# The first attention of a fused kernel: another order on TensorE, loads asked for later, the residual added on GpSimd

**Profile.** How to read it: one execution, slowest core, us unless ns; L and a number is a source line. 1 busy time by engine, 2 the same in 40 slices (tenths; PEclk the granted TensorE clock), 3 DMA queues, 4 the chain that set the end, 5 groups by cost and what they waited for, 6 DMA issues and landing times.

```text
span 1865.8 us, 30018 instructions
## 1 busy us (share of the span) xinstructions
PE 1635.9 (88%) x10996; PEld 1269.7 (68%) x10996; DVE 1085.6 (58%) x1924; ACT 976.0 (52%) x1985; POOL 584.5 (31%) x478
## 2 busy tenths in 40 slices
PE   3666676887999999999999597599999999999898
PEld 1333333444888888888888254488888888888687
DVE  5654444534875444644444556666777777677454
ACT  1344444563553333433333565486787786677443
POOL 1321122211344543333333001344444354434000
PEclk7677766677999999999999698799999999999799
DMA  8544434223444343434340000433533433432210
GB/s 228 162 137 138 127 107 134 79 81 116 119 111 122 99 119 94 114 99 119 104 114 22 10 4 2 139 119 123 187 110 123 136 111 117 147 108 74 80 46 24
DMA packets 110898, 196.27 MB, mean 105 GB/s; under 512 B 14792, under 2 KB 58636, under 8 KB 110240
## 3 DMA queue, kind: packets, MB, share of 16 engines
q1 hardware_dynamic: 110752, 194.34, 35.0%
HBM read 161.35 MB, written 32.02 MB: 104 GB/s over the span
## 4 chain that ended last, share of the span: by engine, by line
PE 74%; DVE 9%; DMA 5%; issue 4%; ACT 4%; SPq 2%; POOL 1%; POOLq 0%; DVEq 0%; ACTq 0%
PE bank L68 16%; PE bank L70 16%; PE bank L69 16%; PE bank L298 4%; PE bank L340 4%; PE bank L1823 3%; PE bank L1791 3%; DMA a_qs<-a_mrow 3%; DVE a_negmax L505 2%; PE bank L1813 1%; POOL e_hidden L1041 1%; SPq L202 1%; PE bank L1323 1%; PE bank L1322 1%; PE bank L1342 1%
## 5 line engine op out<-in xcount | busy, mean ns | idle before, releaser
L1041 POOL TENSOR_TENSOR e_hidden<-e_gated,e_comb_wide 128x512 f32<-128x512 f32 x132 | 211.3, 1601 | 347.6 <-DVE e_gated L1006 331.9
L505 DVE TENSOR_REDUCE a_negmax<-bank 128x4 f32<-128x1024 f32 x128 | 155.7, 1224 | 165.8 <-PE bank L291 165.5
L881 ACT CAST e_hidden_hi<-e_hidden 128x512 fp32r<-128x512 f32 x132 | 82.1, 622 | 319.6 <-POOL e_hidden L1041 319.6
L999 DVE TENSOR_TENSOR e_hidden_lo<-e_hidden,e_hidden_hi 128x512 fp32r<-128x512 f32 x132 | 98.1, 744 | 212.3 <-ACT e_hidden_hi L881 212.3
L70 PE MATMUL bank<-e_x_hi,e_weights_lo 128*128 128x512 f32 (+1 forms) x528 | 210.0, 398 | 0.0
L68 PE MATMUL bank<-e_x_hi,e_weights_hi 128*128 128x512 f32 (+1 forms) x528 | 208.8, 395 | 0.7 <-ACT e_comb_rows L841 0.7
L69 PE MATMUL bank<-e_x_lo,e_weights_hi 128*128 128x512 f32 (+1 forms) x528 | 208.8, 395 | 0.0
L423 ACT ACTIVATE a_exp<-bank 128x512 f32<-128x512 f32 x256 | 138.9, 594 | 131.5 <-PE bank L298 130.5
L1902 ACT ACTIVATE b_turned<-bank,b_swap_bias 64x512 f32<-64x512 f32 x256 | 175.4, 685 | 43.5 <-PE bank L70 39.9
L2051 POOL TENSOR_TENSOR b_turned<-b_turned,b_rope_q 128x512 f32<-128x512 f32 x64 | 82.6, 1291 | 257.4 <-ACT b_turned L1902 257.4
L298 PE MATMUL bank<-a_qs,a_ks 26*128 26x256 f32 x512 | 103.7, 410 | 57.6 <-DMA a_qs<-a_mrow 54.9
(11 more groups left out here) (319 smaller groups left out, 4195.5 us busy)
## 6 DMA issues: line engine op xcount, KB each, us to landing
e_comb_wide<-e_combT SPq DMA_DIRECT2D x130, 256.0 KB, 4.1
e_raw<-in_e_weights SPq DMA_DIRECT2D x64, 384.0 KB, 4.6
b_qk_hi<-b_qk_parts SPq DMA_DIRECT2D x64, 256.0 KB, 2.7
b_qk_lo<-b_qk_parts SPq DMA_DIRECT2D x64, 256.0 KB, 3.0
b_qk_parts<-columns SPq DMA_DIRECT2D x32, 256.0 KB, 5.2
b_vw_hi<-b_v_parts SPq DMA_DIRECT2D x16, 512.0 KB, 3.8
b_vw_lo<-b_v_parts SPq DMA_DIRECT2D x16, 512.0 KB, 5.1
b_o_hi<-b_o_parts SPq DMA_DIRECT2D x64, 128.0 KB, 2.1
```

What stands on the lines that cost most here:

```text
L505: dve.tensor_reduce(m.negmax[b % 2][:, lane:lane + 2, h, :], k.psum[:, first:first + 2, :].rearrange("p s (q n) -> p s q n", q=2), AX.X, A ...
L999: dve.tensor_tensor(lo[0:rows, :], m.hidden[at % 2][0:rows, :], hi[0:rows, :].bitcast(F32), ALU.subtract).then_inc(s.hidden_lo)
L1041: pool.tensor_tensor(m.hidden[i][0:rows, :], m.gated[i][0:rows, :], m.comb_wide[u % E_RING][0:rows, chunk * BANK:(chunk + 1) * BANK], ALU. ...
```

**Starting point.**

| | before |
|---|---|
| median of 3 runs | 1869.09 us (1865.76 to 1871.97) |
| profiled execution | 1867.18 us, its span 1865.8 us |
| first attention in the span | scores from 34.6 us on, last products about 425 us |
| TensorE busy, whole span | 1635.9 us (88%) |
| VectorE, ScalarE, GpSimd busy | 1085.6, 976.0, 584.5 us |

**Task.**

```python
# x, ctx: (16, 128, 256), float32
q = split_heads(einsum('bsf,of->bso', layernorm(x).transpose(0, 2, 1), Wq) + bq)
k = split_heads(einsum('bsf,of->bso', ctx.transpose(0, 2, 1), Wk) + bk)
v = split_heads(einsum('bsf,of->bso', ctx.transpose(0, 2, 1), Wv) + bv)
attn = softmax(einsum('bhqd,bhkd->bhqk', q, k) / sqrt(128))
out = merge_heads(einsum('bhqk,bhkd->bhqd', attn, v))
x = x + tanh(g_xattn[0]) * (einsum('bsf,of->bso', out, Wo) + bo).transpose(0, 2, 1)
...  # experts, mLSTM and the block follow
```

**Modification.** On TensorE a step is taken apart: the scores for the maxima with one head's scores for the exponentials, then half of an earlier product with the values (or the turning back), then the other head's scores, then the other half. LEAD goes from 15 to 17. The turned features and the output projection use the bank of the sums in place of the bank of the turned sums. ScalarE scales the projection and adds its bias, and GpSimd adds it to the residual; before, VectorE did both from the bank, and GpSimd had added the bias ahead. Queries and keys are stored under semaphores of their own; a stack is asked for at step 3 of 16 in place of step 9, and projections and stores come later in the 16 steps. At the start the context of the later batches is loaded after the first two stacks. The diff, cut to its core:

```diff
-LEAD = 15
+LEAD = 17
...
     i, at = t // SPLIT_EVERY + 2, t % SPLIT_EVERY
-    return ({0: "q", 2: "k", 4: "v"}[at], i) if at in (0, 2, 4) and i < A_PAIRS else None
+    return ({8: "q", 10: "k", 12: "v"}[at], i) if at in (8, 10, 12) and i < A_PAIRS else None
...
+def turned_at(t):
+
+    b, at = divmod(t - TURN_AT, A_SLOTS)
+    return b if at == 0 and 0 <= b < NB else None
+
+
+def featured_at(u):
+
+    b, at = divmod(u - 11, A_SLOTS)
+    return b if at == 0 and 0 <= b < NB else None
+
+
+def projected_at(u):
+    b, at = divmod(u - 13, A_SLOTS)
+    return b if at == 0 and 0 <= b < NB else None
...
+        sp.wait_ge(s.q_low if kind == "q" else s.k_low, i + 1)
...
-        sp.wait_ge(ring["stored"][i % A_PARTS], 2 * A_TERMS * DMA * (i // A_PARTS + 1))
+        sp.wait_ge(ring[f"{kind}_stored"][i % A_PARTS], A_TERMS * DMA * (i // A_PARTS + 1))
         if i < A_RING:
             sp.wait_ge(s.ones, A_RING)
         else:
             sp.wait_ge(s.exp_scores, (i - A_RING + 1) * 2 * HEADS)
...
-    load_inputs(0)
-    for dst, name in ((m.wqT, "a_wqT"), (m.wkT, "a_wkT"), (m.wvT, "a_wvT"), (m.woT, "a_woT"), (m.bias, "a_bias")):
+    load(k.ctx, io["ctx"], 0, k.ctx_in)
+    load(k.resid, io["x"], 0, k.x_in)
...
-        load_inputs(chunk)
-    for i in range(2):
-        store(i)
-        stack(i)
+        load(k.resid, io["x"], chunk, k.x_in)
+    for kind in "kq":
+        store(0, kind)
+    for kind in "kq":
+        stack(0, kind)
+    for kind in "kq":
+        store(1, kind)
+    for kind in "kq":
+        stack(1, kind)
+    load(k.ctx, io["ctx"], 1, k.ctx_in)
     for t in range(A_STEPS):
...
-        if at == 5 and i < A_PAIRS:
-            store(i)
-        if at == 9 and i < A_PAIRS:
-            stack(i)
+        if at == STACK_AT and 2 <= i + 1 < A_PAIRS:
+            for kind in "kq":
+                stack(i + 1, kind)
+        if at == STORE_AT and i + 2 < A_PAIRS:
+            for kind in "qk":
+                store(i + 2, kind)
+        if t in (TURN_AT, TURN_AT + A_SLOTS):
+            chunk = 2 + (t - TURN_AT) // A_SLOTS
+            load(k.ctx, io["ctx"], chunk, k.ctx_in)
...
-    def scores(t):
+    def first_scores(t):
...
-        if exponential:
-            if u:
-                pe.wait_ge(s.exped, 2 * u)
-            exp_pair(u, 1, 0)
-            exp_pair(u, 1, 1).then_inc(s.exp_scores)
-
-    def times_v(g):
+
+    def second_scores(u):
+        if u:
+            pe.wait_ge(s.exped, 2 * u)
+        exp_pair(u, 1, 0)
+        exp_pair(u, 1, 1).then_inc(s.exp_scores)
+
+    def times_v(g, kb):
         b, h = divmod(g, GROUPS)
-        pe.wait_ge(s.exped, TILES * (g + 1))
-        pe.wait_ge(s.max_copied, min((g + 3) // GROUPS + 1, NB))
-        if g:
-            pe.wait_ge(s.sums_copied, g)
+        if kb == 0:
+            pe.wait_ge(s.exped, TILES * (g + 1))
+            if g:
+                pe.wait_ge(s.sums_copied, g)
+            else:
+                pe.wait_ge(s.cleared, 1)
+            if h == 0 and b + 1 < NB:
+                pe.wait_ge(s.max_copied, b + 2)
+            if h == 1 and b:
+                pe.wait_ge(s.out_turned, b)
+            if h == 2 and b:
+                pe.wait_ge(s.projected, b)
+        for lane in range(LANES):
+            last = pe.matmul(banks[SUM_BANK][LANE * lane:LANE * lane + HD + 1, 0:POS], m.vaug[:, b, kb, GROUPS * lane + h, :],
+                             m.expo[(TILES * g + lane) % A_EXPS][:, kb, :], start=kb == 0, stop=kb == 1)
+        if kb == 1:
+            last.then_inc(s.weighted)
+
+    def sums_read(u):
+
+        if u >= 3:
+            pe.wait_ge(s.sums_copied, (u - 1) // 2)
         else:
             pe.wait_ge(s.cleared, 1)
-        for kb in range(2):
-            for lane in range(LANES):
-                last = pe.matmul(banks[SUM_BANK][LANE * lane:LANE * lane + HD + 1, 0:POS], m.vaug[:, b, kb, GROUPS * lane + h, :],
-                                 m.expo[(TILES * g + lane) % A_EXPS][:, kb, :], start=kb == 0, stop=kb == 1)
-        last.then_inc(s.weighted)
-
-    def max_to_rows(b):
+
+    def max_to_rows(b, u):
         pe.wait_ge(s.max_split, b + 1)
-        if b:
-            pe.wait_ge(s.sums_copied, GROUPS * b - 3)
-        else:
-            pe.wait_ge(s.cleared, 1)
+        sums_read(u)
         pe.transpose(banks[SUM_BANK][0:2 * LANE, 0:P], m.mparts[b % 2][:, :, :].rearrange("p t c -> p (t c)").bitcast(F32), k.ident[:, :]).then_inc(s.max_turned)
 
     def turn_back(g):
-        b, h = divmod(g, GROUPS)
         pe.wait_ge(s.sums_copied, g + 1)
         if g:
             pe.wait_ge(s.divided, g)
-        if b and h == 1:
-            pe.wait_ge(s.out_turned, b)
-        if b and h == 2:
-            pe.wait_ge(s.added, b)
         for qb in range(2):
             last = pe.transpose(banks[TURN_BANK][:, qb * P:(qb + 1) * P], m.sumT[g % 2][:, qb * P:(qb + 1) * P], k.ident[:, :])
         last.then_inc(s.turned_back)
 
-    def to_features(b):
-        pe.wait_ge(s.divided, min(GROUPS * (b + 1) + 1, GROUPS * NB))
+    def to_features(b, u):
+        pe.wait_ge(s.divided, GROUPS * (b + 1))
+        sums_read(min(u, A_LAST + 2))
         for qb in range(2):
-            last = pe.transpose(banks[TURN_BANK][:, qb * P:(qb + 1) * P], m.outq[b % 2][:, qb, :, :].rearrange("p h d -> p (h d)"), k.ident[:, :])
+            last = pe.transpose(banks[SUM_BANK][:, qb * P:(qb + 1) * P], m.outq[b % 2][:, qb, :, :].rearrange("p h d -> p (h d)"), k.ident[:, :])
         last.then_inc(s.out_sums)
 
-    def residual(b):
+    def residual(b, u):
         pe.wait_ge(s.out_turned, b + 1)
-        pe.wait_ge(s.divided, min(GROUPS * (b + 1) + 2, GROUPS * NB))
-        pe.matmul(banks[TURN_BANK][:, 0:POS], m.woT[:, :], m.outT[b % 2][:, :], start=True, stop=True).then_inc(s.proj_sums)
+        sums_read(min(u, A_LAST + 2))
+        pe.matmul(banks[SUM_BANK][:, 0:POS], m.woT[:, :], m.outT[b % 2][:, :], start=True, stop=True).then_inc(s.proj_sums)
 
     pe.wait_ge(s.weights_in, 5 * DMA)
...
-        scores(t)
+        first_scores(t)
+        if u % 2 == 0 and 4 <= u < A_LAST + 4:
+            turn_back((u - 4) // 2)
+        if u % 2 and 3 <= u < A_LAST + 3:
+            times_v((u - 3) // 2, 1)
+        if 0 <= u < A_LAST:
+            second_scores(u)
+        if u % 2 == 0 and 2 <= u < A_LAST + 2:
+            times_v((u - 2) // 2, 0)
+        if turned_at(t) is not None:
+            max_to_rows(turned_at(t), u)
+        if featured_at(u) is not None:
+            to_features(featured_at(u), u)
+        if projected_at(u) is not None:
+            residual(projected_at(u), u)
         if projection_of(t):
             project(*projection_of(t))
-        if t % A_SLOTS == TURN_AT % A_SLOTS and TURN_AT <= t < A_LAST + TURN_AT:
-            max_to_rows((t - TURN_AT) // A_SLOTS)
-        if u % 2 == 0 and 2 <= u < A_LAST + 2:
-            times_v((u - 2) // 2)
-        if u % 2 and 3 <= u < A_LAST + 3:
-            turn_back((u - 3) // 2)
-        if u % A_SLOTS == 4 and u >= 12:
-            to_features(u // A_SLOTS - 1)
...
+    def residual(b):
+        act.wait_ge(s.proj_sums, b + 1)
+        if b >= 2:
+            act.wait_ge(s.added, b - 1)
+        act.activation(m.proj[b % 2][:, :], banks[SUM_BANK][:, 0:POS], ACT.Identity, bias=m.late_bias[:, 0:1], scale=k.gates[:, 0:1]).then_inc(s.projected)
...
+        if turned_at(t - 1) is not None:
+            max_to_rows(turned_at(t - 1))
+        if featured_at(u - 1) is not None:
+            to_features(featured_at(u - 1))
+        if projected_at(u - 1) is not None:
+            residual(projected_at(u - 1))
+        if t and projection_of(t - 1) and projection_of(t - 1)[0] != "v":
             high(*projection_of(t - 1))
         if 0 <= u < A_LAST:
-            exponentials(u)
-        if t % A_SLOTS == TURN_AT % A_SLOTS and TURN_AT <= t < A_LAST + TURN_AT:
-            max_to_rows((t - TURN_AT) // A_SLOTS)
-        if u % 2 == 0 and 2 <= u < A_LAST + 2:
-            times_v((u - 2) // 2)
-        if u % A_SLOTS == 4 and u >= 12:
-            to_features(u // A_SLOTS - 1)
+            exponentials(u, 0)
+        if u % 2 and 3 <= u < A_LAST + 3:
+            times_v((u - 3) // 2)
+        if 0 <= u < A_LAST:
+            exponentials(u, 1)
...
-        if u % A_SLOTS == 7 and u >= 15:
-            b = u // A_SLOTS - 1
-            dve.wait_ge(s.proj_sums, b + 1)
-            dve.wait_ge(s.biased, b + 1)
-            dve.scalar_tensor_tensor(k.resid[:, b, :], banks[TURN_BANK][:, 0:POS], k.gates[:, 0:1], k.resid[:, b, :], ALU.mult, ALU.add).then_inc(s.added)
...
-        pool.tensor_scalar(k.resid[:, b, :], k.resid[:, b, :], m.late_bias[:, 0:1], None, ALU.add).then_inc(s.biased)
...
+    for t in range(A_STEPS):
+        u = t - LEAD
+        b, at = divmod(t - A_SLOTS, A_SLOTS)
+        if at == 0 and 0 <= b < NB:
...
+        if projected_at(u - 1) is not None:
+            b = projected_at(u - 1)
+            pool.wait_ge(s.projected, b + 1)
```

(1 more changed line is left out.)

**Predicted.** The prediction took TensorE as busiest in the first attention, with the change acting on its waits. Gains of 54.9, 18.3, 6 and 5 us against 8 us of costs gave about -76 us: 1794 us, range 1768 to 1828 us.

**Outcome.** Change in run time: -2.9%.

The changed kernel took 1810.63 us (median of 4 runs, 1807.19 to 1825.70) against 1867.42 us: a ratio of 0.9712, 95% interval 0.9649 to 0.9775. In a second set of runs it took 1795.86 us (median of 5) against 1862.67 us, 0.9619 (0.9566 to 0.9671). The changed kernel's executions spread from 1784.8 to 1829.6 us over both, and the mean clock granted to TensorE in them from 0.927 down to 0.898, the shorter ones with the higher clock.

What follows compares the result with a forecast made beforehand.

Steps and rivals of the forecast that it cites:

- two small transfers: First attention, TensorE: waits of the exponentials' scores for the rows of maxima, 54.9 us, would nearly all go.
- Residual and quotients: First attention, TensorE: the 18.3 us wait for the residual would go, and most of 6.5 us for quotients, counted as 6.
- The start: Start of the kernel: less work ahead of the first stack would save 5 us.
- two more steps of lead: First attention: the longer lead would cost 3 us, set against the gains.
- hand-overs of a bank: First attention: new hand-overs on the shared sums bank would cost 5 us.
- unchanged in the mean: TensorE: its granted clock would stay the same in the mean, so no time was added or taken for it.
- the 84 us that the prediction summed as gains: Forecast savings: 54.9 us for rows of maxima, 18.3 for the residual, 6 for quotients, 5 at the start.
- The rival that was priced: Split scores and value sums make TensorE await more exponentials: 114 us more than the gain, about 1907 us; slower, chance 0.04.

**Why the prediction was right, and which terms of it were wrong.**

**The main cause: loads that no longer stand ahead of the rows of maxima.** Asking for a stack of queries and keys when its slot has long been free, as the only edit of the kernel before, took it from 1867.3 to 1798.4 us; TensorE's waits for the two small transfers, 54.9 us before, were gone. The whole change gave 1810.6 us in one set of runs and 1795.9 us in another, so no further gain of its other parts is shown. The prediction named this cause, two small transfers issued behind a stack's eight loads and those behind a wait for a slot, and sized it at nearly all of 54.9 us; TensorE's idle time fell by 54.4 us with this edit alone. The rest of its 70 us is 6.9 us of busy time, at a mean clock of 0.75 after 0.70, and some 8 us behind the attention that no term of the prediction holds. That loads ahead delay the rows without any wait for a slot is seen at the first of the six waits, where the slot was free: TensorE waited 6.4 us there, and with the loads moved away not at all.

**Residual and quotients: the waits went, the time did not.** The prediction added 18.3 + 6 us for waits on the residual and the quotients. Over the whole stage they were 38.9 us, as it left out a second wait for the quotients, ahead of the output projection (6.3 us in its window). All but 0.6 us vanished from the trace. But with the later stacks alone, where 39.8 us of them (over the whole stage) remain, the attention ended at 363.7 us, and with the whole change at 365.4 us. What removed them was paid with something else. The start, put at 5 us, came out: the first scores began at 27.9 us in place of 33.7.

**The term that was missing: the split makes TensorE's own work longer.** The prediction set 8 us against the gains, for two more steps of lead and for hand-overs of a bank. Hand-overs came to some 5 us (1.9, 1.7 and 1.4 us in the waits for ScalarE's copy of the sums). TensorE's busy time in the attention, however, rose from 277.7 to 312.3 us, for the same products. Two heads' scores together had taken 0.74 us at the 0.50 clock, with the products running over each other on four lanes; split, they take 0.72 + 0.72 us. With only the scores put together again in the changed kernel TensorE was busy 36.3 us less, and 31.7 us of idle time came back, most of it waits for the sums and the exponentials: the split hides waits at about the price of the waits.

**The clock was not "unchanged in the mean", as the prediction took it.** It rose from 0.70 to 0.76 in the mean and became two long levels: 16 steps took 34.2 us at the full clock and 53.1 us at 0.50. Executions of the one changed kernel spread from 1784.8 to 1829.6 us with it, so a sum of waits could not be sharper than some 20 us to either side. That the time came out so near is in part luck, as two errors met: over the whole stage 94.3 us of idle time went, more than the 84 us that the prediction summed as gains, and 34.7 us of busy time came, of which it had nothing.

**The rival that was priced.** The strongest way to a slower kernel was TensorE waiting out one or two more exponentials per step, 114 us. Its waits for exponentials are below 1 us in the changed kernel. Yet the split can cost that much in another way: put alone beside the later stacks, on the old banks and with undivided value sums, it took the kernel from 1798.4 to 1924.4 us, 110.9 us of it busy time of TensorE at a mean clock of 0.55. And the changed kernel with undivided value sums took 1890.4 us at a clock of 0.52. So the two halves of the value sums are what this order needs to come out even; how they do it is not shown. With the old timing of projections, stores and stacks put back into the changed kernel it took 1942.3 us: the 52.1 us of waits, and 77.6 us of busy time more at a clock of 0.56.

What stays open: what in the order of the products brings the clock to one level or the other, and why the later stages differ by up to 13 us between kernels whose later code is the same.

**What to carry to other kernels.**

Look first for small transfers that wait in a queue behind large ones, and for a wait in that queue that holds both back; asking for the large ones when nothing has to be waited for was one edit, and worth the whole gain. Before taking a packed group of small products apart to fill a wait, compare the time of the parts with that of the group in the timeline: here 1.44 us for 0.74, at the lower clock. And where busy time, not idle time, changes between two traces with the same products, read the granted clock by stretch before looking for more work.

**What the runs showed of the hardware.**

A TensorE that never rests can stay at the low clock: in the changed kernel it was busy for all of 89.0 us at 0.50, the 1.2 GHz level (in another execution for all of 120 us), and with whole value sums it was busy 94% of 421 us at a mean of 0.52. In other stretches of the changed kernel the same steps ran at 0.99 and a busy share of 94 to 96%. The Trainium skill (TensorE: Matmul & The Clock Gate, "What's actually happening") says that the clock is low by default and that activity of the engine releases it; by the busy time that the profile shows, in which the ends of products are modelled, this does not hold here, and the measurement decides. Between those two kernels only the value sums differ, sixteen products in one place of two steps or eight in each of two places, and 80 to 95 us hung on it.

A small transfer behind large ones of the same queue lands late: the rows of maxima, 16 KB each, landed 7.5 to 9.3 us after their issue where eight loads of 192 KB were issued right ahead of them, and at most 2.4 us after it, at the first of these places, with the stacks asked for later and none ahead.
